# A graph-and-attention layer kernel: the preparation block merged into the first pass

## The chip, the cores and the metric

One NeuronCore of one Trainium2 chip runs the whole program. The metric is the device time in microseconds (us) of one execution; a kernel is given by the median of its runs. TensorE is PE (its weight loads PEld), VectorE DVE, ScalarE ACT, GpSimd POOL, SyncE SP.

## The reference

10000 nodes with 512 features, 2500 edges sorted by target. After a layer norm, a graph convolution and a global linear attention are added to x, and a mixture of small experts follows:

```python
xn = layernorm(x)                                    # 10000 x 512
deg = segment_sum(ones, dst) + 1                     # self loops counted
norm = rsqrt(deg)[src] * rsqrt(deg)[dst]
x = x + segment_sum((xn @ W)[src] * norm, dst) + self_loop + b     # gnn
x_mid = xn @ W_in + b_in                             # 8 heads of 64
q = softmax(x_mid @ Wq, over 32 slices);  k = softmax(x_mid @ Wk, over all nodes)
x = x + (q @ (k^T @ (x_mid @ Wv))) @ W_out + b_out   # mix
x = x + ffn(layernorm(x))                            # 8 experts, top 2, then a layer norm
```

## The kernel before

The program is five blocks one after the other. At the end of each block all engines meet before the next block starts. Within a block each engine has its own list of instructions, and semaphores order them.

**prepare** (lines 180 to 421) makes what the first pass needs. It loads W_in and W_gnn (1 MB each), folds Wq and Wk into W_in on TensorE (32-bit transposes, L317, and products, L326, copied out by ScalarE), finds the largest absolute weight (L351, L380 on DVE, then the all-reduce over partitions on POOL, L256), turns it into a power-of-two scale, and writes each weight as two half-precision parts, `w_hi` (ACT, L306) and `w_lo` (DVE, L411). Beside that it loads `src` and `dst` with one edge per partition and column (L281, L284: 4-byte elements), splits each target into a low and a high part (L356 to L363), builds 20 one-hot tiles for the low part (128 columns, DVE, L366) and 20 for the high part (79 columns, POOL, L253), multiplies them on TensorE (L337) into a table of degrees, and derives `dinv` and a table of it in memory.

**first_pass** (lines 425 to 734) runs over 79 tiles of 128 nodes, spread over the engines with the offsets that `over_tiles` lists: `(2, halve)` means that in step s the engine handles tile s + 2. Per tile: ACT takes sum and sum of squares (L649, L655), POOL makes the reciprocal deviation (L520, L524, L529), ACT normalises twice, to 32 and to 16 bits (`halve`, L663, L668), DVE subtracts them for the low half (`low_half`, L569), SP transposes both halves by DMA (`transpose`, L497), TensorE multiplies with the graph weights (`h_product`, L704) and with the folded attention weights (`qk_product`, L715), 12 matmuls each. Then h and y (x plus the self loop, L626) are stored, q is normalised, transposed on TensorE and kept, k is kept. Every fourth tile POOL gathers `dinv` of 128 edge targets (L547, L550) and keeps it two steps later (L559). SP issues, in each step and in this order, transpose(s + 1), store_halves(s + 2), store(s) and load(s + 5), and it waits in that order.

**second_pass** sums k^T x over the tiles and lets POOL gather h by edge source (L829) and scatter-add the messages to y (L846). **fold** combines the remaining weights: it has an all-reduce on POOL (L1180) behind a memset (L1175) and behind a loop that clears every semaphore of the first two blocks (L1176). **third_pass** finishes each tile.

Of the kernel before, what the change touches and what calls it, by code (L numbers as in the profile page):

```python
# [37 lines left out]
P = 128  # L38
# [17 lines left out]
SPARE = P  # L56
Y_SLOTS = 4
GROUP = 4

# [21 lines left out]
def over_tiles(eng, unroll, stages):  # L81


    ahead, behind = max(o for o, _ in stages), min(o for o, _ in stages)
# [3 lines left out]
    def peeled(lo, hi):  # L88
        for s in range(lo, hi):
            for o, body in stages:  # L90
                if 0 <= s + o < TILES:
                    body(Tile(s + o))

    peeled(-ahead, start)
    with eng.Fori(0, count) as j:
        for c in range(unroll):
            for o, body in stages:
                body(Tile(start + c + o, unroll, j))
# [81 lines left out]
def prepare(nc, keep, f, src, dst, W_gnn, W_in, b_in, Wq, Wk, dinv_table, y_table):  # L180

    with ExitStack() as st:
        m = Arena(nc, st, st, keep.k)
        win = m.sb("p_win", [P, KD, D])
        wg = m.sb("p_wg", [P, KD, D])
        winT = m.sb("p_winT", [P, PAIRS, D])
        wqk = m.sb("p_wqk", [P, KD, D])
        bd = m.sb("p_bd", [P, 2, 2, SLICE])
        bcol = m.sb("p_bcol", [P, PAIRS])
        bcolB = m.sb("p_bcolB", [P, PAIRS, 64])  # L190
        brow = m.sb("p_brow", [64, D])
        brow_hi = m.sb("p_brow_hi", [64, D], F16)
        peak = m.sb("p_peak", [P, 2])
        peakb = m.sb("p_peakb", [P, 1])
        peak_all = m.sb("p_peak_all", [P, 2])
        pow2 = m.sb("p_pow2", [P, 2])
        wscale = m.sb("p_wscale", [P, 2])
        iota_i = m.sb("p_iota_i", [P, P], I32)
        iota = m.sb("p_iota", [P, P])
        spare_i = m.sb("p_spare_i", [P, 1], I32)  # L200
        part = m.sb("p_part", [P, 2, ETILES], I32)
        partf = m.sb("p_partf", [P, 2, ETILES])
        hot_lo = m.sb("p_hot_lo", [P, ETILES, P], F16)
        hot_hi = m.sb("p_hot_hi", [P, ETILES, TILES], F16)
        deg = m.sb("p_deg", [P, TILES])
        root = m.sb("p_root", [P, TILES])
        error = m.sb("p_error", [P, TILES])
        dinvT = m.sb("p_dinvT", [TILES, P])
        zero = m.sb("p_zero", [P, D])
        ones = m.sb("p_ones", [P, 1])  # L210
        trial = m.sb("p_trial", [P, 1])
        ps_t = m.ps("pp_t", [P, 2, D])
        ps_w = m.ps("pp_w", [P, 2, D])
        ps_b = m.ps("pp_b", [64, D])
        ps_d = m.ps("pp_d", [P, D])
        ps_i = m.ps("pp_i", [P, D])

        (win_in, wg_in, bd_in, bcol_in, edges_in, dinv_out, spare_out) = (
            m.sem("p_" + n) for n in ("win_in", "wg_in", "bd_in", "bcol_in", "edges_in",
                                      "dinv_out", "spare_out"))  # L220
        (filled, ident_ok, iota_ok, pool_own, peaks_ok, peak_all_ok, deg_ok, dinv_ok, dve_own,
         winT_ps, winT_ok, wqk_ps, wqk_ok, bcolB_ok, brow_ps, hot_ok, deg_ps, dinvT_ps, dinvT_ok,
         codes_ok, wscale_ok, w_hi_ok, root_ok, ones_ok) = (
            m.sem("p_" + n) for n in (
                "filled", "ident_ok", "iota_ok", "pool_own", "peaks_ok", "peak_all_ok", "deg_ok",
                "dinv_ok", "dve_own", "winT_ps", "winT_ok", "wqk_ps", "wqk_ok", "bcolB_ok", "brow_ps", "hot_ok",
                "deg_ps", "dinvT_ps", "dinvT_ok", "codes_ok", "wscale_ok", "w_hi_ok", "root_ok",
                "ones_ok"))

        with nc.Block() as block:  # L230
            @block.gpsimd
            def _(pool):
                own = Chain(pool, pool_own)
                own.do(nc.gpsimd.memset(keep.ident[:], 0.0))
                nc.gpsimd.memset(bd[:], 0.0).then_inc(filled, 1)
                nc.gpsimd.memset(keep.src[:], 0).then_inc(filled, 1)
                nc.gpsimd.memset(keep.dst[:], N).then_inc(filled, 1)
                nc.gpsimd.memset(zero[:], 0.0).then_inc(filled, 1)
                own.do(nc.gpsimd.memset(keep.mhalf[:], -0.5))
                own.do(nc.gpsimd.memset(f.ident16[:], 0.0))  # L240
                own.settle()
                nc.gpsimd.affine_select(out=keep.ident[:], in_=keep.ident[:], compare_op=ALU.not_equal,
                                        fill=1.0, base=0, pattern=[[-1, P]],
                                        channel_multiplier=1).then_inc(ident_ok, 1)

                own.do(nc.gpsimd.affine_select(out=f.ident16[:], in_=f.ident16[:], compare_op=ALU.not_equal,
# [63 lines left out]
            def _(pe):  # L310
                pe.wait_ge(ident_ok, 1)
                pe.wait_ge(win_in, 16)
                for j in range(PAIRS):
                    if j >= 2:
                        pe.wait_ge(winT_ok, j - 1)
# [6 lines left out]
                for k in range(KD):  # L322
                    if k >= 2:
                        pe.wait_ge(wqk_ok, 2 * (k - 1))
# [1512 lines left out]
```

## Time and profile before

| | us |
|---|---|
| three runs, lowest / median / highest | 1096.78 / 1101.49 / 1101.67 |
| the profiled execution | 1104.36 |
| its span in the trace | 1102.3 |
| busy: PE / DVE / ACT / POOL | 996.8 / 810.7 / 725.1 / 573.6 |

The span is that of the instructions on the engines; the execution's own time lies 2.06 us above it. Times of rows are counted from the span's start. Busy PE time counts matmuls whose ends are modelled. A row of the order-of-time view gives start, duration, engine, line, the tile written and read, and in brackets how long the engine stood idle before it and who let it go. Many small tiles of `prepare` and `fold` lie in one large buffer, so rows name them all `k_logits`.

### The profile page before, as it was taken

What the parts mean: (1) busy time and instruction counts of PE and PEld (TensorE: products, weight loads), DVE (VectorE), ACT (ScalarE), POOL (GpSimd) and SP (SyncE); (2) the same over time, 40 slices, a digit from 0 to 9 for tenths busy, and PEclk for the clock granted to TensorE, in tenths of its full rate; (3) what the DMA queues carried; (4) which work ended last, traced back from release to release, by engine and by line L of the source; (5) the groups of instructions that cost most, each with busy time, mean ns of one, the idle gap of its engine ahead of it and who ended that gap; (6) DMA issues with size and microseconds to landing.
All of it is one profiled execution on the core that took longest, in us unless ns stands there. A gap on an engine that the chain in (4) does not pass through costs nothing. (4 is left out here: it accounts for less than half of the span.)

```text
span 1102.3 us, 22252 instructions
## 1 busy us (share of the span) xinstructions
PE 996.8 (90%) x5581; PEld 548.4 (50%) x5581; DVE 810.7 (74%) x2131; ACT 725.1 (66%) x1605; POOL 573.6 (52%) x1063
## 2 busy tenths in 40 slices
PE   4099999999999999969989955999999999999983
PEld 3044444444444444434444432666666666666651
DVE  4467777777777777765555636479899998999987
ACT  2577777777777777734545523677777777777752
POOL 4134434333433433334444411577887888888783
PEclk9599999999999999979999977999999999999998
DMA  3278888988888888838888862123333332333112
GB/s 88 76 228 243 246 242 242 244 242 244 243 242 246 240 243 244 219 122 223 235 228 206 214 181 60 60 67 107 108 105 114 98 116 105 105 107 103 69 59 87
DMA packets 186009, 183.29 MB, mean 166 GB/s; under 512 B 106601, under 2 KB 109336, under 8 KB 185936
## 3 DMA queue, kind: packets, MB, share of 16 engines
q1 hardware_dynamic: 175248, 171.93, 52.4%
q0 software_dynamic: 5120, 10.50, 4.3%
q10 hardware_dynamic: 5568, 0.02, 0.3%
q8 instruction: 29, 0.48, 0.2%
q14 instruction: 44, 0.36, 0.1%
HBM read 74.13 MB, written 87.47 MB: 147 GB/s over the span
## 5 line engine op out<-in xcount | busy, mean ns | idle before, releaser
L704 PE MATMUL ap_h<-w_hi,a_xT 128*128 128x512 f16 x632 | 189.6, 382 | 12.0 <-DMA a_xT<-a_x 12.0
L715 PE MATMUL ap_qk<-w_hi,a_xT 128*128 128x512 f16 x632 | 188.1, 379 | 0.0
L535 POOL TENSOR_TENSOR a_q<-a_q,a_total 128x256 f32<-128x256 f32 x79 | 54.5, 690 | 139.4 <-DVE a_total L616 139.4
L1478 PE MATMUL cp_z<-k_logits 128*128 128x264 f16 x948 | 121.4, 279 | 0.0
L704 PE MATMUL ap_h<-w_lo,a_xT 128*128 128x512 f16 x316 | 120.7, 382 | 0.0
L715 PE MATMUL ap_qk<-w_lo,a_xT 128*128 128x512 f16 x316 | 119.9, 379 | 0.0
L1509 PE MATMUL cp_o<-k_logits 128*128 128x512 f16 x474 | 115.2, 379 | 0.0
L1457 PE MATMUL cp_a<-k_logits,qT_hi 128*128 128x512 f16 x316 | 107.9, 385 | 6.7 <-PEq L1127 6.7
L1751 POOL TENSOR_TENSOR k_logits<-k_logits 128x512 f32<-128x512 f32 x79 | 108.0, 1367 | 1.6 <-ACT c_x L1598 1.5
L1007 PE MATMUL bp_g<-b_x,b_k_hi 128*128 128x512 f16 (+1 forms) x316 | 95.3, 383 | 11.5 <-DVE b_k_lo L882 11.4
L704 PEld LDWEIGHTS ap_h<-w_hi,a_xT 128*128 128x128 f16 x632 | 62.0, 98 | 87.9 <-DMA a_xT<-a_x 12.5
L1478 PEld LDWEIGHTS cp_z<-k_logits 128*128 128x128 f16 x948 | 93.6, 99 | 15.0 <-issue 0.3
L715 PEld LDWEIGHTS ap_qk<-w_hi,a_xT 128*128 128x128 f16 x632 | 61.8, 98 | 57.6
L1576 DVE SCALAR_TENSOR_TENSOR c_x<-c_x,c_mean,k_logits 128x512 f32<-128x512 f32 x79 | 80.7, 1021 | 1.8 <-POOL c_mean L1738 1.8
L674 ACT ACTIVATE a_q<-a_q,unscale 128x256 f32<-128x256 f32 x79 | 40.1, 508 | 62.9 <-DVE a_q L603 62.9
L577 DVE TENSOR_TENSOR a_q<-ap_qk,g 128x256 f32<-128x256 f32 x79 | 33.5, 425 | 50.9 <-PE ap_qk L715 50.9
L1524 DVE SCALAR_TENSOR_TENSOR k_logits<-cp_a,m_unscale,c_y 128x512 f32<-128x512 f32 x79 | 59.2, 749 | 15.2 <-PE cp_a L1457 7.1
L960 ACT ACTIVATE b_k<-b_k,b_ln_act 128x256 f32<-128x256 f32 (+1 forms) x79 | 39.6, 502 | 46.5 <-DVE b_k L873 46.5
L1509 PEld LDWEIGHTS cp_o<-k_logits 128*128 128x128 f16 x474 | 46.3, 98 | 47.5
L520 POOL TENSOR_SCALAR a_var<-a_ssq 128x1 f32<-128x1 f32 x79 | 14.9, 189 | 100.7 <-ACT ap_square L655 99.4
L1569 DVE SCALAR_TENSOR_TENSOR c_x<-cp_o,c_o_scale,c_x 128x512 f32<-128x512 f32 x79 | 59.1, 748 | 9.2 <-PE cp_o L1509 6.5
L1598 ACT ACTIVATE c_x<-k_logits,c_shift,c_rs 128x512 f32<-128x512 f32 x79 | 63.2, 800 | 1.9 <-POOL c_shift L1676 1.8
(268 smaller groups left out, 2478.6 us busy)
## 6 DMA issues: line engine op xcount, KB each, us to landing
a_x<-in_x SPq DMA_DIRECT2D x78, 256.0 KB, 2.9
x_table<-a_x SPq DMA_DIRECT2D x78, 256.0 KB, 2.1
y_table<-a_x SPq DMA_DIRECT2D x78, 256.0 KB, 2.0
b_x<-x_table SPq DMA_DIRECT2D x78, 256.0 KB, 4.5
c_y<-y_table SPq DMA_DIRECT2D x78, 256.0 KB, 2.7
out_x<-k_logits SPq DMA_DIRECT2D x78, 256.0 KB, 2.0
h_table<-a_h SPq DMA_DIRECT2D x39, 256.0 KB, 2.0
h_table<-g SPq DMA_DIRECT2D x39, 256.0 KB, 2.0
```

The lines of the kernel that those rows point to most:

```text
L535: nc.gpsimd.tensor_tensor(heads(qb[:, q, :]), heads(qb[:, q, :]), total[:, t.slot(R), :].unsqueeze(2).to_broadcast([P, HEADS, SLICE]), ALU ...
L704: last = nc.tensor.matmul(ps_h[:, b, :], xT[:, b, half, k * P:(k + 1) * P], ws[:, k, D:2 * D], start=(k == 0 and n == 0), stop=(k == KD - ...
L715: last = nc.tensor.matmul(ps_qk[:, b, :], xT[:, b, half, k * P:(k + 1) * P], ws[:, k, 0:D], start=(k == 0 and n == 0), stop=(k == KD - 1 a ...
L1007: last = nc.tensor.matmul(ps_g[:, c, :], ks[:, cols], part, start=(t.j is None and t.base == 0 and n == 0), stop=(t.j is None and t.base = ...
L1457: last = nc.tensor.matmul(ps_a[:, b, :], qs[:, t.n, c * P:(c + 1) * P], ms[:, c, :], start=(c == 0 and n == 0), stop=(c == 1 and n == 2))
L1478: last = nc.tensor.matmul(ps_z[:, 0:ZC], xs[:, b, k * P:(k + 1) * P], ws[:, k, :], start=False, stop=(k == KD - 1 and n == 2))
L1509: last = nc.tensor.matmul(ps_o[:, b, :], hs[:, b, c * P:(c + 1) * P], ws[:, c, :], start=False, stop=(c == 1 and n == 2))
L1524: nc.vector.scalar_tensor_tensor(x1[:, q, :], ps_a[:, b, :], f.m_unscale[:], yb[:, t.slot(Y), :], ALU.mult, ALU.add, accum_out=sum1[:, q:q ...
L1569: nc.vector.scalar_tensor_tensor(x2[:, q, :], ps_o[:, b, :], o_scale[:, q:q + 1], x2[:, q, :], ALU.mult, ALU.add, accum_out=sum2[:, q:q + ...
L1576: nc.vector.scalar_tensor_tensor(x2[:, q, :], x2[:, q, :], mean2[:, q:q + 1], f.gain[:], ALU.subtract, ALU.mult).then_inc(sem["gained_ok"], 1)
L1598: nc.scalar.activation(x2[:, q, :], x1[:, q, :], ACT.Identity, bias=shift1[:, q:q + 1], scale=rs1[:, g, 0, q % G:q % G + 1]).then_inc(sem[ ...
L1751: nc.gpsimd.tensor_tensor(x1[:, q, :], x1[:, q, :], f.offset[:], ALU.add).then_inc(sem["offset_ok"], 1)
```

## The change

`prepare` is removed as a block. Its work stands at the head of the first pass's lists, in the same block as the 79 tiles.

- SP loads W_in, then x tile 0, then W_gnn, then x tiles 1 to 4, without a wait. Tiles 0 and 1 are normalised between the steps of the preparation (each engine's stages get a third number, the first tile that the loop handles).
- Edges are loaded as 20 rows of 128 (contiguous), cast to 32-bit floats and transposed on TensorE.
- The scale of the folded weights comes from a bound, 64 times the largest of |W_in|, |b_in| times the largest of |Wq|, |Wk|. It no longer needs the folded product. The four maxima cross partitions by a TensorE transpose, a DVE reduction and a small TensorE product. POOL's all-reduce of L256 is gone.
- The folded weights stay in PSUM, and `w_hi` and `w_lo` are made from there (8 pieces of 256 columns; 4 of 512 for W_gnn).
- POOL builds the 20 low one-hot tiles (128 columns) with tiles 0 and 1's deviations between them; DVE builds the high one in one instruction of 20 x 79 columns.
- TensorE's list before its loop ends with the degree product and the product for the bias row. Its first `h_product` waits for the first weight halves, its first `qk_product` for all of them. The bias row, the transpose of `dinv` and the store of its table come in steps 0 and 1 of the loops.
- DVE's list ahead of its loop, in order: casts, target parts (`codes_ok`), the columns of b_in, maxima of b_in, of Wq and Wk and of W_in, `hot_hi`, maximum of W_gnn, the reduction of the four maxima, `low_half` of tile 0, scales (`wscale_ok`), the four low parts of W_gnn, degrees, `low_half` of tile 1, the eight low parts of the folded weights, the bias row's halves, `dinv`, and two copies of the bias row, which wait for TensorE's step 0.
- `gather_dinv` and `keep_dinv` run four tiles later (offset -4 for 0), so POOL's list ends in step 82 for 80.
- The clearing of used semaphores (77 before, 83 after) moves from `fold` to the first eight steps of POOL's list in the second pass.

```diff
-def prepare(nc, keep, f, src, dst, W_gnn, W_in, b_in, Wq, Wk, dinv_table, y_table):
...
 # first_pass, SP
-                over_tiles(sp, U, [(1, transpose), (2, store_halves), (0, store), (5, load)])
+                sp.dma_start(win[:], W_in.rearrange("(k p) n -> p k n", p=P)).then_inc(win_in, 16)
+                load(Tile(0))
+                sp.dma_start(wg[:], W_gnn.rearrange("(k p) n -> p k n", p=P)).then_inc(wg_in, 16)
+                for n in range(1, 5):
+                    load(Tile(n))
+                sp.wait_ge(filled, 4)
+                sp.dma_start(y_table[N:N + SPARE, :], zero[:]).then_inc(spare_out, 16)
+                over_tiles(sp, U, [(1, transpose), (2, store_halves), (0, store), (5, load, 5)])
...
 # POOL
-                over_tiles(pool, U, [(3, rstd), (-2, normalise_q), (0, gather_dinv), (0, keep_dinv)])
...
+                def hot_rows(lo, hi):
+                    for j in range(lo, hi):
+                        nc.gpsimd.tensor_scalar(hot_lo[:, j, :], iota[:], partf[:, 0, j:j + 1], None,
+                                                ALU.is_equal).then_inc(hot_lo_ok, 1)
+                pool.wait_ge(codes_ok, 1)
+                hot_rows(0, 8)
+                rstd(Tile(0))
+                hot_rows(8, 14)
+                rstd(Tile(1))
+                hot_rows(14, ETILES)
+                over_tiles(pool, U, [(3, rstd, 2), (-2, normalise_q), (-4, gather_dinv), (-4, keep_dinv)])
...
 # ACT, ahead of its loop, behind nine DMA issues (edges, Wq and Wk, b_in)
+                copy_winT(0, 2)
+                total_x(Tile(0))
+                square_x(Tile(0))
+                copy_winT(2, PAIRS)
+                halve(Tile(0))
+                total_x(Tile(1))
+                square_x(Tile(1))
+                act.wait_ge(wscale_ok, 1)
+                high_weights(0, KD)
+                halve(Tile(1))
+                high_weights(KD, 3 * KD)
...
 # PE, h_product; then the list ahead of the loop
+                    if t.j is None and t.base == 0:
+                        pe.wait_ge(w_hi_ok, KD + 2)
+                        pe.wait_ge(w_lo_ok, KD + 2)
...
+                qk_weights(3)
+                pe.wait_ge(hot_hi_ok, 1)
+                pe.wait_ge(hot_lo_ok, ETILES)
+                for j in range(ETILES):
+                    last = nc.tensor.matmul(ps_q[:, 0, 0:TILES], hot_lo[:, j, :], hot_hi[:, j, :],
+                                            start=(j == 0), stop=(j == ETILES - 1))
+                last.then_inc(deg_ps, 1)
...
+                over_tiles(pe, U, [(0, h_product), (-3, q_transposes), (0, qk_product), (0, bias_row),
+                                   (0, dinv_transpose)])
...
 # second_pass, POOL
-                over_tiles(pool, X, [(3, gather), (-2, scatter)])
+                def release(t):
+                    if t.j is None and t.base < X:
+                        for handle in used_sems[t.base::X]:
+                            nc.gpsimd.sem_clear(handle)
+                over_tiles(pool, X, [(3, gather), (-2, scatter), (0, release)])
...
 # fold, POOL
-                for handle in used_sems:
-                    nc.gpsimd.sem_clear(handle)
```

## Rows read from the trace of the kernel before

**Rows 1.** From the page: busy tenths of PE in 40 equal slices.

```profile
PE   4099999999999999969989955999999999999983
```

**Rows 2.** Windows: PE, PEld, DVE, ACT, POOL busy, granted clock, DMA share, GB/s.

```profile
54.00:58.00 4.00, 3.96 (x10) 1.50 (x11) 0.69 (x1) 2.22 (x4) 1.87 (x5) 0.50 0.62 155
58.00:62.00 4.00, 4.00 (x20) 1.76 (x19) 1.29 (x3) 3.10 (x7) 1.28 (x3) 0.98 0.52 187
```

**Rows 3.** Order of time, 0 to 58 us: preparation and first tiles.

```profile
6.58 1.94 PE L317 MATMUL pp_t<-ident,k_logits 128*128 128x128 f32 x8 [6.58 <-DMA k_logits<-in_L_mix_W_in]
...
13.28 0.18 DVE L356 TENSOR_SCALAR k_logits<-dst_t 128x20 int32<-128x20 int32 x1 [1.26 <-DMA dst_t<-in_dst]
...
13.93 0.18 DVE L363 CAST k_logits<-k_logits 128x40 f32<-128x40 int32 x1
...
14.14 4.09 DVE L366 TENSOR_SCALAR k_logits<-k_logits 128x128 f16<-128x128 f32 x20
14.31 10.04 POOL L253 TENSOR_SCALAR k_logits<-k_logits 128x79 f16<-128x79 f32 x20 [11.09 <-DVE k_logits L363]
...
24.40 0.93 PE L337 MATMUL pp_d<-k_logits 128*128 128x79 f16 x20 [0.93 <-POOL k_logits L253]
24.91 2.27 DVE L380 TENSOR_REDUCE k_logits<-k_logits 128x1 f32<-128x2048 f32 x1
...
30.07 0.37 POOL L256 PARTITION_ALL_REDUCE k_logits<-k_logits  x1 [5.72 <-issue]
...
33.51 4.99 ACT L306 ACTIVATE w_hi<-k_logits 128x512 f16<-128x512 f32 x8
...
41.41 1.32 SPq L479 DMA_DIRECT2D a_x<-in_x  x3
...
50.37 1.37 SPq L497 DMA_TRANSPOSE a_xT<-a_x  x1
...
54.04 1.03 PE L704 MATMUL ap_h<-w_hi,a_xT 128*128 128x512 f16 x2 [12.01 <-DMA a_xT<-a_x]
```

**Rows 4.** Groups by line on POOL: count, busy us, mean ns, idle before.

```profile
L524 POOL TENSOR_TENSOR a_rs<-a_var,mhalf 128x1 f32<-128x1 f32 x79 | 44.0, 556 | 6.6
```

**Rows 5.** Order of time, DVE, 46 to 68 us: low half and self loop.

```profile
56.32 0.69 DVE L569 TENSOR_TENSOR a_x<-ap_xn,a_x 128x512 f16<-128x512 f32 x1 [4.07 <-ACT a_x L668]
...
59.59 0.75 DVE L626 SCALAR_TENSOR_TENSOR a_x<-a_h,dinv,a_x 128x512 f32<-128x512 f32 x1 [2.58 <-ACT a_h L688]
```

**Rows 6.** Order of time, 60 to 67 us: third tile's product starts.

```profile
66.44 0.59 PE L704 MATMUL ap_h<-w_hi,a_xT 128*128 128x512 f16 x2
```

**Rows 7.** Order of time, 470 to 489 us: end of the first pass.

```profile
470.79 1.06 POOL L550 DMA_INDIRECT a_dinv_rows<-dinv_table,a_index  x1 [0.77 <-POOL a_index L547]
...
485.60 0.61 POOL L535 TENSOR_TENSOR a_q<-a_q,a_total 128x256 f32<-128x256 f32 x1 [0.58 <-DVE a_total L616]
...
487.41 0.42 DVE L620 SCALAR_TENSOR_TENSOR qT_lo<-ap_q,qT_hi 128x256 f16<-128x256 f32 x1 [0.77 <-ACT qT_hi L679]
```

**Rows 8.** The line L550 by itself: time from issue to landing.

```profile
DMA to landing us min/median/max: 2.8/3.7/4.6
```

**Rows 9.** Order of time, 638 to 677 us: the fold.

```profile
654.62 0.17 DVE L1262 TENSOR_SCALAR k_logits<-k_logits 128x4 f32<-128x4 f32 x1
...
658.73 0.39 POOL L1180 PARTITION_ALL_REDUCE k_logits<-k_logits  x1 [9.60 <-issue]
...
659.58 0.60 ACT L1154 ACTIVATE k_logits<-fp_w 128x512 f32<-128x512 f32 x1 [0.26 <-PE fp_w L1218]
...
663.21 6.65 PE L1224 MATMUL fp_m<-k_logits 128*128 128x512 f32 x8 [3.67 <-DVE k_logits L1295]
...
666.50 8.14 SPq L1139 DMA_DIRECT2D k_logits<-k_logits  x12
```

**Rows 10.** Order of time, POOL, 488 to 640 us: first and last scatter of 20.

```profile
500.08 1.86 POOL L846 DMA_INDIRECT y_table<-b_msg,b_dst_at  x1 [4.61 <-ACT b_msg L976]
...
639.49 1.58 POOL L846 DMA_INDIRECT y_table<-b_msg,b_dst_at  x1 [6.70 <-DMA y_table<-b_msg,b_dst_at]
```

More of the change, by code:

```diff
@@ L81, in over_tiles @@
 def over_tiles(eng, unroll, stages):
[L84 removed]
+    stages = [stage if len(stage) == 3 else (*stage, 0) for stage in stages]
+    ahead, behind = max(o for o, _, _ in stages), min(o for o, _, _ in stages)
     start = unroll * -(-(unroll - behind) // unroll)
@@ new lines, in first_pass, with weight, half_of, by_heads @@
+        halves = [(wg[:, k, :], (k, D), 1) for k in range(KD)]
+        halves += [(ps_w[k], (k, qk), 0) for k in range(KD) for qk in range(2)]
+        def weight(w, c, at):
+            if c == 0:
+                return by_heads(w, at[1])
+            return w
+        def half_of(to, c, at):
+            if c == 0:
+                return to[:, at[0], at[1] * QC:(at[1] + 1) * QC].rearrange("p (j c) -> p j c", j=PAIRS)
+            return to[:, at[0], D:2 * D]
+        def by_heads(ap, qk):
+            return ap.rearrange("p (j q c) -> p q j c", j=PAIRS, q=2)[:, qk]
@@ new lines, in _ @@
+                low_weights(0, KD)
+                dve.wait_ge(deg_ps, 1)
+                nc.vector.tensor_scalar(deg[:], ps_q[:, 0, 0:TILES], 1.0, None, ALU.add).then_inc(deg_ok, 1)
+                low_half(Tile(1))
+                low_weights(KD, 3 * KD)
+                dve.wait_ge(brow_ps, 1)
+                for qk in range(2):
+                    own.do(nc.vector.tensor_scalar(
+                        brow_hi[:, qk * QC:(qk + 1) * QC].rearrange("p (j c) -> p j c", j=PAIRS),
+                        by_heads(ps_q[0:64, 0, :], qk), wscale[0:64, 0:1], None, ALU.mult))
@@ new lines, in dinv_transpose, with transpose_win @@
+                def dinv_transpose(t):
+                    if t.j is None and t.base == 1:
+                        pe.wait_ge(dinv_ok, 1)
+                        nc.tensor.transpose(ps_q[0:TILES, 1, 0:P], keep.dinv[:], keep.ident[:]).then_inc(dinvT_ps, 1)
+                def transpose_win(j):
+                    if j >= 2:
+                        pe.wait_ge(winT_ok, j - 1)
+                    for k in range(KD):
+                        last = nc.tensor.transpose(ps_q[:, j % 2, k * P:(k + 1) * P],
+                                                   win[:, k, j * P:(j + 1) * P], keep.ident[:])
+                    last.then_inc(winT_ps, 1)
@@ new lines, in qk_weights @@
+                def qk_weights(j):
+                    pe.wait_ge(winT_ok, j + 1)
+                    for k in range(KD):
+                        last = nc.tensor.matmul(ps_w[k][:, j * P:(j + 1) * P], winT[:, j, k * P:(k + 1) * P],
+                                                bd[:].rearrange("p q h s -> p (q h s)"), start=True, stop=True)
+                    if j == PAIRS - 1:
+                        last.then_inc(wqk_ps, 1)
+                pe.wait_ge(ident_ok, 1)
+                pe.wait_ge(edgesf_ok, 1)
```

493 lines of the change are left out of this document (249 added, 244 removed).

## The prediction, made before the changed kernel ran

> **What bounds the kernel now.** I read the page's slices first. TensorE is busy nine tenths or more through the first pass [rows 1], but the first two slices hold 4 and 0 tenths: until about 54 us almost nothing is multiplied. The loops themselves are not touched by the change, so what it is worth lies at the head of the first pass, at its end, in the fold, and at the start of the second pass. The chain of waits breaks where a block ends, because all engines meet there, so I read those four places in order of time instead.
>
> At the head the reader is to see three chains one behind the other. W_in has landed at 6.58, but DVE starts on the targets only at 13.28, because the edges come as 4-byte elements. The all-reduce starts at 30.07, although DVE's last large maximum ended at 27.18 (L380), and the halves of the weights run from 33.51 to about 39.6. Only then, at 41.41, is the first x tile loaded, and its transposed halves let TensorE start at 54.04, after 12.01 us of waiting for that DMA [rows 3]. From 41.41 to 54.04 are 12.6 us in which the weights are ready and x is not.
>
> **The change part by part.** I time the new head by the moment TensorE starts `h_product` of tile 0 (54.04 before), along the two chains that end last.
>
> Edges. ACT issues four loads after POOL's first memsets, from about 1.5 us on; an issue costs 0.44 (three in 1.32, L479), so the last is out at 3.2. Landing: the nearest row is a small gather at a quiet time, 2.8 us (the shortest in [rows 8]), so 6.0; above, it may queue behind the two weight loads and two x tiles, and W_in alone needed until 6.58, so 10. I take 6.0, as these loads have a queue of their own. Cast, two transposes (0.24 each: eight in 1.94, L317), then eight small DVE steps as from 13.28 to 14.11 before [rows 3], and two crossings: codes ready at 7.6 (bound 12).
>
> POOL chain. From the codes POOL makes 20 low rows of 128 columns. Before, it made 20 of 79 columns in 10.04, 0.50 each [rows 3]. If the price doesn't depend on width that is 0.50, if it is proportional 0.81; I take 0.65 as the middle: 13.0 (10.0 to 16.2). Between them lie two `rstd` of three operations, the longest 0.56 [rows 4], with their waits about 1.3 each: 2.6. So the low rows end at 7.6 + 13.0 + 2.6 = 23.2. Degree matmuls 0.93 (L337), degree addition and `low_half` of tile 1 (0.69, [rows 5]) with two crossings 1.2, two low parts of the first folded piece at about 0.45: `h_product` at 26.3.
>
> DVE and ACT chain. After the codes: bias columns, a maximum of 2048 columns 2.27 (L380), `hot_hi` of 1580 columns, at 0.69 for 512 (L569, [rows 5]) 2.1, a second maximum 2.27: 15. Crossing partitions and the bounds, some ten short operations between DVE and TensorE: about 4 more, 19. Four high weights at 0.62 (eight in 4.99, L306): 21.5; `halve` of tile 1 about 1.6 and `low_half` 0.7: 23.8. This is 1.4 us before the POOL chain's 25.2 at the same point, so POOL ends last and DVE and ACT are cover; x is hidden, as tile 0's halves are due at 18 and its transpose, issued 3.7 us before use (50.37 to 54.04, [rows 3]), is due at 22. If that cover went, the four micros from 22 to 26 are lost first.
>
> The Trainium skill (GPSIMD Engine Reference, section 4.1, Engine selection) puts elementwise work on a tile on VectorE and not on GPSIMD. This speaks against the POOL rows, and the trace agrees: DVE made 20 rows of 128 columns in 4.09 us where POOL needed 10.04 for 79 [rows 3]. By it the rows on DVE would end the POOL chain some 9 us sooner, but DVE's own chain would grow by 4.
>
> Refill. The first tiles start with less lead than before. TensorE needs 4.4 us for the first product (54.04 to about 58.5, at 0.50 of the clock for most of it) and 2.6 for the second [rows 2]. The bias row comes behind them, at 26.3 + 7.0 + 0.6 = 33.9. DVE stands in front of it until then: two copies 0.9, `low_half` of tile 2 0.69, self loop 0.75 [rows 5], which gives 36.3. SP waits in its order: store of halves, of h, of y, load of tile 5 take 0.44 each, three of them behind the self loop, so transpose 2 is issued at 37.6 and lands 3.7 later at 41.3. TensorE would be free for tile 2 at 39.1, so it stalls 2.2. Before, tile 2 started at 66.44 [rows 6]; now 41.3: 25.1 us gained. With the first start moved from 24.7 (rows at 0.50; the other chain then ends last) to 33.5 (codes at 12 and rows at 0.81), and a refill stall of 0 to 4, the gain lies between 17 and 29. From tile 2 on I cost the loop at nothing: per step its instructions and their order on each engine are those of before.
>
> End of the first pass. `gather_dinv` of the last group now stands behind the last `normalise_q`, which ends at 486.21 (L535). Index copy and wait about 1.0, landing 2.8 (the quiet end; 4.6 at most, [rows 8]), the copy that keeps it 0.2: 490.2, against DVE's last work at 487.83 (L620, [rows 7]): +2.4, at most +4.4. This is a new wait at the block's end and nothing covers it; before, L550 was issued at 470.79, fifteen us ahead of the end.
>
> Fold. DVE is done with the maxima at 654.79; POOL starts the all-reduce at 658.73, after 9.60 us in which it waits for nothing that the trace shows. Before L256, where no clearing stands, that idle time is 5.72. I read the difference, 3.9 us, as 77 clears at 0.05 each. Without them the all-reduce starts at 654.85, 3.9 sooner. Next late are the copies on ACT, which end at 660.18 (L1154), so L1224 moves from 663.21 to 660.25, -3.0; SP's twelve small loads (L1139), which are issued until 674.64 and end the block about as late as DVE, move by the full 3.9 [rows 9]. I take -3.5 (-3.0 to -4.4, the upper end if the matmuls of L1224, 0.83 each, also get faster).
>
> Second pass. 83 clears are 4.2 us of POOL, half a us in each of eight steps. POOL's first scatter waits 4.61 for ACT [rows 10], which hides them; uncovered they cost 4.2. I take 0.
>
> Sum: -25.1 + 2.4 - 3.5 = -26.2. The profiled execution took 1104.36, its span being 1102.3 and 2.06 lying around it; that makes 1078.2. It lay 2.9 above the median of the runs, so against the median 1101.49 the forecast is 1075.3, said as 1075.
>
> **The rivals.**
> *The head is late.* POOL rows at 0.81 and codes at 12 give `h_product` at 33.5, +7.2: 1082. For it: 3.3 MB of x and weights now stream while the edges load. Against: the edges' own queue. The Trainium skill (GPSIMD Engine Reference, section 8, Key points) says that GpSimd shares its SBUF interfaces with VectorE and suffers from DVE instructions with two inputs, which `hot_hi` is; that would stretch the rows in the same direction. No row here shows it: L253 ran its 0.50 while L366 ran beside it.
> *Only x is hidden.* If the preparation keeps its length in the new order (TensorE's list must pass every step before the loop), only the 12.6 us from 41.41 to 54.04 go: 1101.5 - 12.6 + 2.4 - 3.5 = 1088. Against: the all-reduce with its 5.72 us and the 4-byte edges with about 6 are gone from it.
> *The second pass pays the clears.* Scatters hang on each other; the last one waits 6.70 for its predecessor's landing [rows 10]. If a late start is never made good: 1075 + 4.2 = 1079.
> *Slower: transposes stay late.* SP issues transpose(s + 2) behind store(s) and its landing takes 3.7. If the short lead of the first tiles persists, each of 77 tiles loses its lateness; from 0.34 us per tile on it eats the 26 us, at 0.5 it gives 1114. For it: the queue waits in order. Against: in steady state TensorE is full [rows 1], and in one step it has 5.2 us of work for a path of about 6.5 spread over nearly two.
> *The change doesn't do what it says* would be the second rival.
>
> **How the numbers follow.** Forecast, 1069 to 1080: 0.57. Late head, 1080 to 1086: 0.17. Only x hidden: 0.08. Clears paid: 0.06. Better than 1069 (rows at 0.50, clock up early): 0.05. Transposes late: 0.07, of which 0.04 beyond the loss of all gain and 0.03 about even. A measurement tells 0.5% (5.5 us) from no change. So faster 0.93, same 0.03, slower 0.04. The range 1067 to 1086 takes in forecast, late head, clears and most of the better cases, a good 0.8.
>
> **What would show it.** `h_product` first at 26 (25 to 33), preceded by POOL's low rows; a single DMA wait of about 2 us before tile 2; the first pass's last instruction a POOL copy, 2 to 4 us behind DVE's; the all-reduce of the fold right behind the maxima; scatters at their old spacing after the third. A first `h_product` after 40, or DMA waits of TensorE in every tile, would make it wrong.

## The result and the profile after

The changed kernel takes 1087.12 us (median of four runs, 1081.94 to 1089.90) against 1101.55 for the kernel before on the same chip: ratio 0.988, 95% interval 0.9854 to 0.9906. A second comparison of five rounds gave 1084.42 against 1097.88, 0.9883 (0.9866 to 0.9901). So it is faster by 13 to 14 us, where 26 were forecast, and at most 34 by the upper end of the range.

Both kernels were profiled twice, because single profiles of the same kernel differ by up to 7 us. Read from TensorE's rows at the borders of the stages (us, both profiles; forecast of the prediction beside them):

| stage | before | after | difference of the means | forecast |
|---|---|---|---|---|
| start to the last transposes of the first pass | 486.27, 486.25 | 468.08, 466.17 | -19.1 | -25.1 |
| from there to the next block | 1.97, 1.97 | 5.84, 5.82 | +3.9 | +2.4 |
| second pass | 158.72, 151.59 | 152.46, 154.95 | -1.5 | 0 |
| fold | 29.59, 29.65 | 28.22, 27.82 | -1.6 | -3.5 |
| third pass | 425.75, 425.84 | 429.80, 427.44 | +2.8 | 0 |
| span | 1102.3, 1095.3 | 1084.4, 1082.2 | -15.5 | -26.2 |

The second pass is no finding: at the same code it spans 7.1 us in the kernel before, and twelve profiles with the changed head lie between 150.9 and 157.0. The other four rows repeat within 2.4 us and are what has to be explained; the fold's gain is less certain than its two pairs look, as the experiments show. The page's busy tenths of TensorE show only that the idle head is one slice long now ([rows 1] had 4, 0):

```profile
PE   3899999999999999959999767999999998999973
```

The head in order of time, DVE first (start, duration, engine, line, operation, in brackets idle time before and who ended it). The cast of the edges waits 6.42 us for their DMA and the copy of the bias columns another 2.49, where in [rows 3] DVE began on the targets at 13.28:

```profile
9.55 0.28 DVE L509 CAST k_logits<-k_logits 20x256 f32<-20x256 int32 x1 [6.42 <-DMA k_logits<-in_dst]
...
13.89 0.31 DVE L523 COPY k_logits<-k_logits 128x256 f32<-128x256 f32 x1 [2.49 <-DMA k_logits<-in_L_mix_b_in]
...
16.57 1.79 DVE L534 TENSOR_TENSOR k_logits<-k_logits 128x1580 f16<-128x1580 f32 x1
...
24.73 0.29 DVE L564 TENSOR_SCALAR k_logits<-k_logits 128x2 f32<-128x2 f32 x1
```

POOL in the same stretch. The twenty low rows take 4.81 + 3.51 + 3.90 = 12.2 us, 0.59 to 0.65 each, but the power in the first `rstd` takes 2.04 and in the second 0.57 ([rows 4] had 0.556 on the mean). It began while DVE's `hot_hi` (L534, 16.57 to 18.36) ran:

```profile
11.59 4.81 POOL L415 TENSOR_SCALAR k_logits<-k_logits 128x128 f16<-128x128 f32 x8 [7.79 <-DVE k_logits L521]
...
16.75 2.04 POOL L352 TENSOR_TENSOR a_rs<-a_var,mhalf 128x1 f32<-128x1 f32 x1
...
19.20 3.51 POOL L415 TENSOR_SCALAR k_logits<-k_logits 128x128 f16<-128x128 f32 x6
...
23.07 0.57 POOL L352 TENSOR_TENSOR a_rs<-a_var,mhalf 128x1 f32<-128x1 f32 x1
...
24.04 3.90 POOL L415 TENSOR_SCALAR k_logits<-k_logits 128x128 f16<-128x128 f32 x6
```

In the second profile `hot_hi` ran from 16.87 to 18.66. The power had begun before it and took its usual time, and the step after it took 1.31 for 0.27:

```profile
16.73 0.58 POOL L352 TENSOR_TENSOR a_rs<-a_var,mhalf 128x1 f32<-128x1 f32 x1
17.48 1.31 POOL L357 TENSOR_SCALAR a_shift<-a_sums,a_rs 128x1 f32<-128x1 f32 x1 [0.17 <-POOL a_rs L352]
```

TensorE: the degree product waits for POOL, then comes the bias row's product (L823), and only then the first `h_product`, at 31.88 (31.13 in the second profile) where [rows 3] had 54.04. Tile 2 waits 2.35 us for its transposed halves; in [rows 6] it started at 66.44:

```profile
28.09 1.49 PE L817 MATMUL ap_q<-k_logits 128*128 128x79 f16 x20 [2.88 <-POOL k_logits L415]
30.01 1.94 PE L823 MATMUL ap_q<-k_logits 128*64 128x128 f32 x8 [0.43 <-DVE k_logits L576]
31.88 1.03 PE L733 MATMUL ap_h<-w_hi,a_xT 128*128 128x512 f16 x2
...
46.31 0.60 PE L733 MATMUL ap_h<-w_hi,a_xT 128*128 128x512 f16 x2 [2.35 <-DMA a_xT<-a_x]
```

After that wait the granted clock fell once more in this profile (windows: TensorE busy, clock, DMA share, GB/s), to the lower of its two levels, 1.2 GHz; in the second profile the wait was 2.34 us and the clock stayed at 1.00 through the same windows. The loop was 1.2 us shorter there (435.0 us from the first product to the last transposes, for 436.2):

```profile
46.00:48.00 2.00, 1.69 (x7) 0.90 1.04 365
48.00:50.00 2.00, 2.00 (x6) 0.50 0.96 208
50.00:52.00 2.00, 2.00 (x8) 0.74 0.42 150
```

The end of the first pass on POOL. In the kernel before, POOL's last normalisation ended at 486.21 [rows 7] and its first instruction of the next block came 1.98 later:

```profile
488.20 0.10 POOL L812 MEMSET b_ones<- 128x1 f16 x1 [1.98 <-POOLq L472]
```

In the changed kernel the index copy, the gather and the copy that keeps it follow the last normalisation, and the next block starts the same 1.98 behind that copy:

```profile
467.41 0.61 POOL L363 TENSOR_TENSOR a_q<-a_q,a_total 128x256 f32<-128x256 f32 x1 [0.58 <-DVE a_total L484]
...
468.90 1.01 POOL L381 DMA_INDIRECT a_dinv_rows<-dinv_table,a_index  x1 [0.75 <-POOL a_index L378]
471.72 0.18 POOL L390 COPY dst_dinv<-a_dinv_rows 128x1 f32<-128x1 f32 x1 [1.81 <-DMA a_dinv_rows<-dinv_table,a_index]
473.88 0.10 POOL L906 MEMSET b_ones<- 128x1 f16 x1 [1.98 <-POOLq L291]
```

The fold, DVE's last step on the maxima and POOL's all-reduce (two views of one stretch, [rows 9] had 654.62 and 658.73). No clears stand before it, and POOL still stands idle for 8.49 us:

```profile
635.61 0.17 DVE L1359 TENSOR_SCALAR k_logits<-k_logits 128x4 f32<-128x4 f32 x1
...
637.03 0.39 POOL L1277 PARTITION_ALL_REDUCE k_logits<-k_logits  x1 [8.49 <-issue]
```

The third pass, whose code the change does not touch, stalls once. DVE stands idle for 2.56 and then 1.25 us, waiting for nothing that the profile shows ("issue"), and TensorE waits 3.00 us for it. No such row exists in either profile of the kernel before:

```profile
904.01 0.99 DVE L1673 SCALAR_TENSOR_TENSOR c_x<-c_x,c_mean,k_logits 128x512 f32<-128x512 f32 x1 [2.56 <-issue]
906.24 0.42 DVE L1659 TENSOR_TENSOR k_logits<-cp_h,k_logits 128x256 f16<-128x256 f32 x1 [1.25 <-issue]
...
906.90 0.39 PE L1602 MATMUL cp_o<-k_logits 128*128 128x512 f16 x1 [3.00 <-DVE k_logits L1659]
```

### The profile page after: what moved, and what is told of

Read it like the earlier page. It is cut to its first block and busy times, and to the rows that moved or that the text cites. A ratio compares the mean times of both kernels' runs of the same rounds, so it can differ in the third digit from the quotient of the medians.

```text
span 1084.4 us, 22250 instructions
## 1 busy us (share of the span) xinstructions
PE 997.0 (92%) x5586; PEld 549.4 (51%) x5586; DVE 810.3 (75%) x2125; ACT 722.9 (67%) x1601; POOL 576.9 (53%) x1063
## 5 line engine op out<-in xcount | busy, mean ns | idle before, releaser
L1621 DVE SCALAR_TENSOR_TENSOR k_logits<-cp_a,m_unscale,c_y 128x512 f32<-128x512 f32 x79 | 59.2, 749 | 15.4 <-PE cp_a L1554 7.3
L1703 ACT ACTIVATE k_logits<-k_logits,c_sum 128x512 f16<-128x512 f32 x79 | 56.9, 720 | 15.8 <-DVE k_logits L1621 15.8
```

Source lines behind the costliest of these rows:

```text
L1621: nc.vector.scalar_tensor_tensor(x1[:, q, :], ps_a[:, b, :], f.m_unscale[:], yb[:, t.slot(Y), :], ALU.mult, ALU.add, accum_out=sum1[:, q:q ...
L1703: nc.scalar.activation(square[:, 0], x1[:, q, :], ACT.Square, bias=sum1[:, q:q + 1], scale=-float(D), accum_out=ssq1[:, q:q + 1]).then_inc ...
```

## The experiments

**The two kernels again.** No edit.

> The changed kernel itself, a second profile and five rounds. Theory A: the front gain (18.2 us at TensorE's last loop work) and the late tail (3.9) belong to the code and come back within 0.5 us: second pass starts at 473.9 again, first product at 31.9. Theory B: the other three differences (second pass 6.3 us shorter, fold 1.4 shorter, third pass 4.05 longer) are run to run: then the second pass's 152.5 and the third pass's 429.8 come out several us elsewhere. Rival: they belong to the change (clears gone from the fold, other SBUF or DMA order), and repeat within 1 us.

> The kernel before itself, a second profile. Theory B (passes two and three vary by some us from run to run, at the same code): second pass other than 158.7 and third other than 425.7 by 2 us or more in at least one of the two, while the first product is again at 54.0 and the second pass begins at 488.2 within 0.5. Rival: all stages repeat within 1 us, and the 6.3 and 4.05 belong to the change.

Measured: the table above. The tail repeats to 0.02 us, the first product to 0.75, the front to 1.9, so theory A's half a us was too narrow at the front. The second pass of the kernel before came out at 158.7 and 151.6: theory B holds for that row. It falls for the third pass, which took 425.75 and 425.84 before and 429.80 and 427.44 after, so that loss belongs to the change. The fold took 29.6 twice before, and 28.2 and 27.8 after; but over the eleven profiles of this document that have no clears in it, it takes 26.8 to 29.2, so its gain is little more than its scatter.

**The gather two steps earlier.**

```diff
-over_tiles(pool, U, [(3, rstd, 2), (-2, normalise_q), (-4, gather_dinv), (-4, keep_dinv)])
+over_tiles(pool, U, [(3, rstd, 2), (-2, normalise_q), (-2, gather_dinv), (-2, keep_dinv)])
```

> One size changed: the gather of dinv and the copy that keeps it stand two steps behind their tile, not four. Theory: POOL's last copy sets the end of the first pass; with the last gather two steps earlier (some 11 us) it lands before the last normalisation, POOL's last work is again that normalisation (L363, ends 468.0), and the second pass begins at 468.0 + 2.0 = 470.0, 3.9 us earlier than the 473.9 of the changed kernel; everything before stays. Rival 1: the block ends with DVE or TensorE and not POOL, gain 0 to 1. Rival 2: the gather, two steps earlier, now holds POOL before a normalisation on the path (its wait for the landing, 2.8 to 4.6 us, at each fourth tile), and the first pass gets longer instead.

Measured: 1078.58 us in its one run (the changed kernel beside it 1084.42). POOL in order of time, end of the first pass:

```profile
466.13 0.62 POOL L363 TENSOR_TENSOR a_q<-a_q,a_total 128x256 f32<-128x256 f32 x1 [0.57 <-DVE a_total L484]
466.69 0.18 POOL L390 COPY dst_dinv<-a_dinv_rows 128x1 f32<-128x1 f32 x1
468.84 0.10 POOL L906 MEMSET b_ones<- 128x1 f16 x1 [1.97 <-POOLq L291]
```

The copy now finds its gather landed, and the next block begins 1.97 behind it. From the last transposes to the next block there are 2.08 us for 5.84 and 5.82: 3.75 gained, as the theory said. The loop (434.9 us) is not longer, so neither rival holds. This is the fastest run of a kernel that does the whole computation; the other 2 us of its lead lie in stages that scatter by as much.

**Refill.**

```diff
+low_half(Tile(2))                     # DVE, ahead of its wait for the bias row
 dve.wait_ge(bias_ps, 1)
 ...
 def store(t):                          # SP
+    if t.j is None and t.base == 0:
+        transpose(Tile(2))             # and left out in its old place
```

> Two orders changed at the first tiles only: DVE takes the low half of tile 2 ahead of its wait for the bias row, and SP issues the transpose of tile 2 ahead of the stores of tile 0. Theory: tile 2's wait of 2.35 us goes, and with it the second fall of the clock (0.50 to 0.74 from 48 to 52 us): tile 2's product at 44.0 (46.31 before), second pass 2.3 to 4 us earlier, at 470 to 471.6. Rival 1: only the stall goes, the clock falls anyway at that place: 2.3. Rival 2: the store of h, now behind, delays tile 2 or 3 in turn (h_out, y_out): 0 to 1.

Measured on TensorE: tile 2 follows without a wait at 44.28, a later tile waits 0.78, and the clock stays up:

```profile
44.28 0.59 PE L741 MATMUL ap_h<-w_hi,a_xT 128*128 128x512 f16 x2
...
50.41 0.60 PE L741 MATMUL ap_h<-w_hi,a_xT 128*128 128x512 f16 x2 [0.78 <-DMA a_xT<-a_x]
```

The loop takes 432.9 us for 435.0 and 436.2, and the block ends at 470.9, inside the theory's 470 to 471.6. It gains 2.1 against the profile without a second fall of the clock and 3.3 against the one with it. That the fall follows from the stall alone is not shown, since in the second profile of the changed kernel the stall was there without it. Its one run took 1088.11 us, more than the changed kernel's 1084.42 beside it, because the third pass (431.7 us) and the fold (29.2) came out long; the gain stands in the first pass only.

**A base with a plain copy.** The next experiments all rest on it. It leaves the halves of x untransposed, so its products are not those of the reference; it serves for the order and the times of the work alone.

```diff
-sp.dma_start_transpose(xT[:, b].rearrange("p a (k n) -> p (a k) n", k=KD),
-                       x16[:, b].rearrange("p a n -> p (a n)")).then_inc(xT_in[b], 16)
+sp.dma_start(xT[:, b].rearrange("p a n -> p (a n)"),
+             x16[:, b].rearrange("p a n -> p (a n)")).then_inc(xT_in[b], 16)
```

> The base of the next experiments: the changed kernel with the transposing DMA of the halves of x replaced by a plain copy of the same bytes, so that the products are not those of the reference; all else stays. Both theories: the first product at 31 to 32 as before, since it waits for the weights and not for x; TensorE's wait before tile 2 gets shorter than 2.35 us by as much as a plain copy lands sooner than the 3.4 us of the transposing one; second and third pass as in the changed kernel, with the one stall of 3.0 us about 252 us into the third pass.

> The plain-copy form again, as the base for the two timed beside it. Theory: its time is that of the changed kernel within 3 us, a ratio of 0.985 to 0.99 to the kernel before, since the copy only shortens one wait of about a us; the third pass stalls once again and takes 427 to 432 us; the second pass comes out anywhere from 150 to 158.

Measured: first product at 32.35 and 32.27, wait before tile 2 of 1.62 and 1.86, the stall in the third pass in both, third pass 429.79 and 427.33, second pass 156.99 and 155.62. The first ran once, in 1087.54 us; the second took 1083.03, 0.9871 (0.9848 to 0.9894) of the kernel before. It behaves as the changed kernel and serves as a base.

**Twelve idle instructions on DVE.**

```diff
-dve.wait_ge(iota_ok, 2)
+for _ in range(25):                    # these make 12 more DVE instructions
+    dve.wait_ge(iota_ok, 2)
```

> The plain-copy form with 12 more instructions on DVE, waits on a semaphore that has long arrived, in the head where DVE idles until 9.5 us; nothing else. In all four profiles with the changed head the third pass stalls once, about 252 us after its first product: DVE L1673 idles 2.6 us and L1659 1.2 us for nothing that the profile shows (<-issue), TensorE 3.0 us behind it; in both profiles of the kernel before it does not, though the third pass's code is the same. Theory: DVE jumps back there, once, to the start of a loop of 272 instructions, and must load code; the changed kernel has 8 DVE instructions fewer ahead of it, so the loop lies otherwise on the blocks in which code is loaded. With 12 more it lies about as before: no such idle row, third pass 425.8 us as twice before, not 427.4 to 431.7, and 44 packets in queue q14 again, not 49. Rival: what differs is data's place in memory or the times of arrival; then the stall stays.

> The 12 idle DVE instructions again, timed. Theory (code loading at the one jump back): no stall in the third pass, 424 to 426 us, and a time 3.0 to 5 us under the base beside it, a ratio 0.003 to 0.005 lower. Rival (the 424.4 of the first look was a lucky run): stall absent or not, the times agree within 2 us.

Measured: no such DVE row, and TensorE runs through. The same 20 us of the third pass, windows of TensorE (length, busy, count, clock, DMA share, GB/s), first the changed kernel:

```profile
902.00:922.00 20.00, 17.00 (x102) 0.91 0.26 85
```

then the plain-copy form with the twelve:

```profile
901.00:921.00 20.00, 20.00 (x133) 1.00 0.32 105
```

and the instruction queue's row on the page (packets, MB, share), changed kernel, then with the twelve (the kernel before has 44 too):

```profile
q14 instruction: 49, 0.40, 0.1%
```

```profile
q14 instruction: 44, 0.36, 0.1%
```

Two of the changed kernel's packets fall into the stall itself. DVE jumps back at 900.78 and goes on with the loop's first instruction at 903.90; the same row for 900.8 to 906.3:

```profile
q14 instruction: 2, 0.02, 0.8%
```

With the twelve DVE jumps back at 898.65, and the queue moves nothing from 898.7 to 904.2. The third pass takes 424.4 and 425.6 us. Over all profiles it took 424.4 to 425.8 without the stall (five) and 427.3 to 431.7 with it (nine). The stall itself costs 3 us; where the clock falls behind it, more: 0.91 in the window above and 429.8 us, while the second profile kept 1.00 and took 427.4. The place of the code decides, not the data: the theory holds. In the times the gain is not resolved. One run each gave 1079.34 us for 1087.54 of the base; timed, it was 1081.88 against 1083.03, ratios of 0.9844 (0.9817 to 0.987) and 0.9871 to the kernel before, with intervals that overlap. The expected 3 to 5 us did not show there; in the two profiled runs second pass and fold together were 2.3 us longer with the twelve, which hides most of it.

**Bulk held behind the small loads.**

```diff
 sp.dma_start(win[:], ...).then_inc(win_in, 16)
+sp.wait_ge(edges_in, 64)
+sp.wait_ge(bd_in, 64)
+sp.wait_ge(bcol_in, 16)
 load(Tile(0))
```

> The plain-copy form with one order changed: SP issues W_in, then waits until the edges, Wq, Wk and the bias have landed, and only then issues x and W_gnn. Theory: the edges landed at 9.5 us and not at 6.0 as forecast because 3.7 MB of x and weights streamed at the same time; now they land at 6 to 7, codes end at 8 (11.39 before), the low rows at 24.5 (27.94), the scales at 22 (25.02), and the first product starts at about 28.6 (31.88 and 31.13 in two runs of the changed kernel). Rival 1: the small loads are slow by themselves (four issues of ACT, landing some 6 us); then codes stay at 11 and all of x only comes later: first product at 31 or later. Rival 2: W_gnn, issued later, sets the scales instead: first product 30 or later although the codes come early.

Measured, DVE first, then POOL, then TensorE:

```profile
6.80 0.28 DVE L512 CAST k_logits<-k_logits 20x256 f32<-20x256 int32 x1 [3.67 <-DMA k_logits<-in_dst]
...
11.22 1.79 DVE L537 TENSOR_TENSOR k_logits<-k_logits 128x1580 f16<-128x1580 f32 x1
```

```profile
8.84 6.37 POOL L418 TENSOR_SCALAR k_logits<-k_logits 128x128 f16<-128x128 f32 x8 [5.04 <-DVE k_logits L524]
...
15.57 0.58 POOL L355 TENSOR_TENSOR a_rs<-a_var,mhalf 128x1 f32<-128x1 f32 x1
...
21.40 4.28 POOL L418 TENSOR_SCALAR k_logits<-k_logits 128x128 f16<-128x128 f32 x6
```

```profile
29.61 0.70 PE L736 MATMUL ap_h<-w_hi,a_xT 128*128 128x512 f16 x2
```

The edges land at 6.8 for 9.6, the codes end at 8.65, the scales at 20.6, and the first product comes 2.74 earlier than in the base; at the last transposes 4.1 are gained. The one run took 1079.98 us for the base's 1087.54, but 3.0 of that lie in the second pass, which scatters. The theory holds, with 29.61 one us later than expected: 0.65 of it stand at the codes (8.65 for 8), the rest in POOL's rows.

The first eight low rows now take 6.37 us for 4.72 to 4.81. `hot_hi`, 1.79 us on DVE, lies beside them, and the power beside which it lay before is back at 0.58 from 2.04, so the two nearly cancel. What POOL began while that instruction ran got 1.5 to 1.65 us longer (1.04 in the second profile of the changed kernel). The last six rows take 4.28 for the 3.51 of the six before them; beside them stand DVE's low parts of W_gnn, which read two inputs too.

The Trainium skill (GPSIMD Engine Reference, section 8, Key points) says that GpSimd shares its SBUF interfaces with VectorE and is held up by its instructions with two inputs. The trace agrees, with these 1.5 us.

**The bias row early.**

```diff
+<the bias row's eight products>        # PE, ahead of the wait for hot_lo and the degrees
 ...
-low_weights(0, KD)                     # DVE, ahead of the degree addition
+low_weights(0, KD + 2)
 ...
+high_weights(KD, KD + 2)               # ACT
 halve(Tile(1))
-high_weights(KD, 3 * KD)
+high_weights(KD + 2, 3 * KD)
```

The degree product goes to another place in PSUM and waits for the scales, so that the bias row's result can stay.

> The plain-copy form with the bias row's eight matmuls (L823, 1.94 us) ahead of the degree matmuls, in TensorE's idle time from 25 to 28 us, and the first two low and high parts of the folded pieces ahead of the halves of tile 1 and of the degree addition. Theory: they stood on the path and were left out of the forecast; the first product then starts right behind the degree matmuls, at 29.7 (27.5 to 29.6 being the end of the degrees in two runs), 1.4 to 2.2 us earlier than 31.13 and 31.88. Rival: the halves of the folded weights end as late (31.2) by the scales' chain, gain 0.7 or less.

Measured on TensorE:

```profile
25.14 1.70 PE L817 MATMUL ap_q<-k_logits 128*64 128x128 f32 x8
28.10 0.92 PE L824 MATMUL ap_q<-k_logits 128*128 128x79 f16 x20 [1.25 <-POOL k_logits L415]
29.86 1.01 PE L734 MATMUL ap_h<-w_hi,a_xT 128*128 128x512 f16 x2 [0.84 <-DVE w_lo L570]
```

29.86 for 32.35 in the base: 2.5 us, somewhat over the 1.4 to 2.2 expected. Three things add up in it. The degree product began 0.5 earlier (28.57 in the base). It was 0.6 faster (0.92 us for 1.49): TensorE had worked until 26.8 us, and the granted clock was 0.89 to 0.96 from 26 to 30 us, where the base had 0.50. The rest goes to the bias row and the two low parts, which moved together, and the parts are the larger share: in the base they end at about 31.7 (from 30.85, two at 0.43), the first product starts at 32.35, and between the two lie 0.16 here, so as an estimate the bias row alone held it by half a us. What is last now is the second low part of the folded weights (0.84 us). At the last transposes 1.6 of the 2.5 are left. The one run took 1079.79 us for the base's 1087.54, and 6.1 of that lie in the second pass.

**Clears back in the fold.**

```diff
 nc.gpsimd.memset(f.b2s[:], 0.0).then_inc(sem["b2_blank"], 1)
+for _ in range(77):
+    nc.gpsimd.sem_clear(used_sems[0])
 pool.wait_ge(sem["peaks_ok"], 5)
```

> The plain-copy form with 77 semaphore clears (of one semaphore) put back on POOL in the fold, ahead of its wait for the maxima, where the kernel before had 77. Theory of the forecast: a clear costs 0.05 us and they stood on the path, so the all-reduce starts 3.9 us later behind the maxima (5 us and more after their end, not 1.25), and the fold is 3.5 to 3.9 us longer than the 26.9 to 28.4 of eight profiles without clears, at 31. Rival: POOL's idle time before an all-reduce is a switch of its own (5.72 us before the first one of the kernel before, 8.49 in the changed kernel without clears), and clears cost about 0.03 in a stretch where POOL waits anyway: the fold gets longer by 0 to 1.4, at most to the 29.6 of the kernel before.

Measured, the base without them, DVE's last step and the all-reduce:

```profile
637.35 0.17 DVE L1359 TENSOR_SCALAR k_logits<-k_logits 128x4 f32<-128x4 f32 x1
...
638.34 0.39 POOL L1277 PARTITION_ALL_REDUCE k_logits<-k_logits  x1 [7.12 <-DVE k_logits L1359]
```

and with them:

```profile
637.86 0.17 DVE L1361 TENSOR_SCALAR k_logits<-k_logits 128x4 f32<-128x4 f32 x1
...
640.37 0.39 POOL L1279 PARTITION_ALL_REDUCE k_logits<-k_logits  x1 [8.54 <-issue]
```

The all-reduce starts 2.34 us behind the end of the maxima for 0.82, and the fold takes 28.7 us for 26.9 (one run, 1089.68 us). But the eleven profiles without clears have 0.43 to 3.07 us there, and folds of 26.8 to 29.2, so neither difference is resolved in one profile. The forecast's 3.5 to 3.9 did not come; the rival's 1.4 was passed by less than the scatter.

What the clears cost can be read from POOL's own queue, by line (count, ns each, first and last start), first the kernel before, then this one:

```profile
L1177 POOLq EVENT_SEMAPHORE_RANGE_CLEAR  x77: 44/44/48, 646.9 to 652.7; - x77
L1180 POOLq MODIFY_POOL_CONFIG  x2: 11/14/16, 653.0 to 653.1; - x2
```

```profile
L1277 POOLq EVENT_SEMAPHORE_RANGE_CLEAR  x77: 37/38/47, 629.7 to 634.5; - x77
L1279 POOLq MODIFY_POOL_CONFIG  x2: 11/11/11, 634.7 to 634.7; - x2
```

The clears begin beside POOL's memset, which ends at 649.13 and 631.83, and run on behind it for 3.9 us before and 2.8 here (77 different semaphores, and one 77 times). From the end of the second row to the all-reduce are 5.65 and 5.68 us. So the idle time before it, 9.60 and 9.54 in the kernel before and 8.54 here, is the clears and some 5.7 us more, and the prediction had read POOL's part rightly. In the changed kernel that second row stands at the memset's end, 628.54; by the same 5.7, as an estimate, POOL would be ready at 634.2, ahead of the maxima's end at 635.78. Why the all-reduce then starts 0.43 to 3.07 behind the maxima, and not at their end, stays open.

The Trainium skill (GPSIMD Engine Reference, section 2.1, Instruction dispatch) says that the first call of a newly loaded POOL routine pays about 6 us (5.95) in which the profile shows no instruction. The idle time of 5.72 in [rows 3] and these 5.65 and 5.68 agree with it.

**All together.** The edits of cp_pad, cp_hold, cp_brow, refill and gather2 on the base.

> All edits together in the plain-copy form: bulk held behind the small loads, bias row early, low half and copy of tile 2 ahead of the stores of tile 0, gather two steps behind its tile, 12 idle DVE instructions. Theory (each term has its own place and they add): first product at 27.3 (32.35 in the base; the low rows at 25.7 and 1.5 for the degrees set it), 1.6 less wait before tile 2, block end 2.0 us behind the last transposes and not 5.8, no stall in the third pass: 5.0 + 1.6 + 3.8 + 3.0 to 5 = 13.4 to 15.4 us under the base, about 1072. Rival: moved up together they meet, POOL's low rows slowed further by DVE's two-input hot_hi beside them, or the products of the first tiles out of cover again: 10 or less.

Measured: 1072.24 us (1070.12 to 1075.01), 0.9774 (0.9748 to 0.98) of the kernel before, 10.8 under the base timed beside it, and 12.6 under it by the spans of the profiled runs; 13.4 to 15.4 were expected. TensorE, then POOL:

```profile
26.18 1.49 PE L836 MATMUL ap_q<-k_logits 128*128 128x79 f16 x20 [4.42 <-POOL k_logits L425]
27.47 1.05 PE L746 MATMUL ap_h<-w_hi,a_xT 128*128 128x512 f16 x2
```

```profile
463.45 0.10 POOL L919 MEMSET b_ones<- 128x1 f16 x1 [1.97 <-POOLq L291]
```

First product 4.8 earlier (5.0 expected), block end 2.09 behind the last transposes (3.7 gained), no stall in the third pass (1.5 gained against a base profile that had kept its clock). What is missing is half of the stall's 3.0 and the refill's 1.6: TensorE's waits in the first tiles fell by 1.0 to 0.86, but the loop is not shorter (433.9 us for 433.7), because the granted clock was 0.50 to 0.53 from 26 to 32 us, over the first 4.5 us of products, where in the base the window from 34 to 36 already has 0.94, some 2 us after the first product. Of the 12.6 another 2.6 lie in the second pass, which scatters by more than that. The rival's 10 is passed in the times by 0.8; its reason, products of the first tiles that meet, holds at the refill. With the transposing DMA the sum was not tried.

## Why the prediction was wrong

The direction was right, and most of the mechanism; four sizes were off, and one loss was not seen at all. At the front the first product came at 31.88 and 31.13 for the 26.3 forecast, 5.6 and 4.8 late: 3.8 of it at the codes (11.39 and 11.45 for 7.6), 1.0 and 0.3 in POOL's chain, 0.8 and 0.7 behind it.

1. *Edges: "I take 6.0, as these loads have a queue of their own."* This step failed. A queue of their own did not help: beside W_in, x and W_gnn the edges were there at 9.55. With the bulk held back they came at 6.80, and the first product 2.7 us sooner. The bound of 10 in the same sentence was nearly reached, and the late-head rival's codes at 12 were near the 11.39 measured; its rows at 0.81 were not.
2. *POOL chain.* 13.0 us were taken for the rows and 12.2 measured. The 1.3 for an `rstd` became 2.8 and 2.4 for the first one, beside `hot_hi` on DVE. The prediction held against this that no row showed it, since L253 kept its pace beside L366; but L366 has one input tensor, and `hot_hi` two.
3. *Degree matmuls, then `h_product`.* The degree product took 1.49 and 1.16 for 0.93; the granted clock was 0.50 from 22 to 34 us in the first profile and from 28 to 34 in the second. The bias row's eight products, 1.94 us, stand between it and `h_product` in TensorE's list. The prediction counted DVE's steps there and left TensorE's own out; as DVE's run beside them, an estimated 0.2 to 0.5 of them lay on the path. Moved forward together with two weight parts they gave 2.5.
4. *Refill: 2.2 us stall, tile 2 fifteen us behind the first product.* Right: 2.35, and 14.4 and 15.2. Not foreseen was the clock's second fall in one of two profiles, 1.2 us.
5. *Tail: +2.4.* POOL's end was taken 4.0 us behind its last normalisation and was 3.9. The baseline failed: DVE's 487.83 was taken as the end, but the next block follows POOL's last instruction by 1.97 to 1.98 us, in both kernels and in gather2. POOL had set the end before already, so its whole 3.9 count.
6. *Fold: -3.5.* The clears did hold POOL 3.9 us, but the all-reduce does not start at the end of the maxima once they are gone, as "654.85, 3.9 sooner" has it: it came 1.25 and 0.82 behind it. The maxima themselves ended 9.4 us after the fold's first product, for 7.8 and 8.5 before. The fold gained 1.6.
7. *Third pass: not named.* +2.8 on the mean: a stall of 3 us at DVE's jump back, which twelve more instructions ahead of the loop take away; the changed kernel has seven fewer there by the trace's records. The prediction costed "from tile 2 on" and the untouched blocks at nothing because their instructions are the same; it did not ask where they lie.

By the table: 6.0 at the front (5.2 at the first product and 0.8 in the loop), 1.5 at the tail, 1.9 in the fold and 2.8 in the third pass, less 1.5 in the second pass, which is scatter, make the 10.7 us between 26.2 and 15.5. "Only x is hidden" gave 1088 and came nearest to the time, but not for its reason: the preparation did get shorter, and the first product came 22 to 23 us sooner, not 12.6.

## What to carry to other kernels

When a head is merged, read every engine's list up to the first step that matters, TensorE's own small products too, and expect a small load which starts beside megabytes of bulk to land late, as here at 9.55 for 6.80, unless the bulk is held back. Ask at each block end which engine it has been waiting for, and take the gap behind that engine into the baseline. If a kernel's untouched part changes its time, look for an idle row that nobody released in the first instructions after a loop's jump back, and try a dozen idle instructions ahead of the loop.

## What the runs showed of the hardware

- One jump back to the start of a loop of 272 DVE instructions cost DVE 2.4 to 2.7 us and TensorE 2.9 to 3.2, in each of nine profiles. It cost nothing in each of five: three with twelve more DVE instructions ahead of it, and two of the kernel before. With the stall the instruction queue q14 moved 49 packets (50 with the clears), and in the changed kernel two of them inside the stall; without it 44.
- The Trainium skill (Runtime: NRT & Kernel Launch, section Instruction fetch mechanics) says that an engine holds its code in a window of two blocks of 256 instructions and that a taken branch to a target outside the window waits for a fetch. The trace agrees with it in that moving a loop of 272 by a dozen places takes the wait away; where the blocks' borders lie no run here shows.
- A two-input DVE instruction of 1.79 us made what POOL began beside it 1.0 to 1.65 us longer, whether that was a 128-element power (2.04 for 0.57), the step behind it (1.31 for 0.27) or rows of 128 columns (6.37 for 4.8). A power that had begun before it kept its 0.58.
- The gap from POOL's last instruction to its first of the next block was 1.97 to 1.98 us at the end of the first pass in every profile.
- 77 semaphore clears held POOL 3.9 us past its memset (2.8 for one semaphore 77 times), and the all-reduce behind them started 5.6 to 5.7 us after POOL's queue was done with them.
